# A macaron block on eight cores: one activation load is issued behind the last down-projection load, and the norm work runs after even row blocks

## The chip, the cores and the metric

The kernel runs on the 8 cores of one Trainium2 chip. Each core works on its own 4 of the 32 sequences and exchanges nothing with the others. The time is device microseconds (us) of the slowest core, for one execution of the whole program; the median of several executions is given.

## The reference

What is computed, cut to the structure. `x` is 32 x 2048 x 1024 in float32.

```python
x = x + 0.5 * ffn(layernorm(x), w_gate, w_up, w_down)
x = x + attn(layernorm(x), ...)      # a long convolution, a gate, three 1024x1024 products
x = x + 0.5 * ffn(layernorm(x), w_gate, w_up, w_down)

def ffn(x, w_gate, w_up, w_down):    # HIDDEN = 1024, INNER = 4096
    gate = silu(bitlinear(x, w_gate))
    up = bitlinear(x, w_up)
    return bitlinear(gate * up, w_down)
# bitlinear: activations rounded to 8 bits by the largest magnitude of their row,
# weights rounded to -1, 0, 1 times one scale; then an ordinary product
```

The change touches only the code that both feed-forward layers share.

## The kernel before

The program has four parts in a row, with a fence between them: preparation (the weights are quantized, transposed by DMA and written to DRAM), the first feed-forward layer, the attention-like layer, and the second feed-forward layer. Every engine works off its own list of instructions in the order in which the Python code emits them, and each instruction first waits for the semaphores of what it needs. So the place of an instruction in the code is its place in its engine's queue. "SP" is the engine that issues the loads; the transposes by DMA are issued by ACT, in order between its activations; stores are issued by POOL.

`ffn_phase` does one feed-forward layer. It walks over 16 macro tiles `m` of 512 rows. A macro tile has four row blocks `r` of 128 rows. For each macro tile:

- `buildB(m, oqs)` does the gate and up products, one quarter `oq` of the 4096 inner columns at a time. Each quarter loads two weight slabs of 2 MB (`tg`, `tu`) into two of the four slots of `f_wb`: slots 0 and 1 for quarters 0 and 2, slots 2 and 3 for quarters 1 and 3. Per row block there are 32 matmuls (L552, L553) into a pair of PSUM tensors, then `Silu` on ACT (L556) and the product with the up half on DVE (L558), which frees both PSUM tensors. There are four PSUM tensors, so two row blocks are in flight.
- `rounds(m, r)` quantizes the 4096 inner values of a row block again: a maximum on DVE (L572), four passes ACT (L583) and DVE (L584), then four transposes by DMA into `f_qT`, issued by ACT (L76). It is emitted inside quarter 3 for row blocks 0 and 1, and after it for 2 and 3.
- `twd1` and `twd2` load the two 4 MB halves of the down-projection weight into the same `f_wb`: the first into slots 0 and 1 once quarter 2 has used them, the second into slots 2 and 3 once quarter 3 has.
- `buildC` does the down projection, 64 matmuls per row block (L631), adds the result to the residual tile `f_x` on DVE (L635) and stores it. After row blocks 0 and 1 it also emits `buildA_rt` for the next macro tile: two row blocks each time. `buildA_rt` reads `f_x` (L493 to L497), computes the norm and the 8-bit scale, writes `f_u` (L518) and issues the transpose into `f_q1T`.
- `buildA_load(m + 1)` loads the 2 MB of `x` that `buildA_rt` needs into the other half of `f_x`. It waits for all that still reads the old content of that half.
- `pending_ln` exists in the first feed-forward layer only. It is a list of four deferred jobs per macro tile (`emit_ln`), which compute the norm of the freshly stored rows for the next layer. In quarters 0 and 1 of the next macro tile one of them is popped after every second row block. One job is two reductions on DVE, a square and an identity pass on ACT, some operations on one column, and a store of 256 KB to `ub`.

Of the kernel before, what the change touches and what calls it, by code (L numbers as in the profile page):

```python
# [113 lines left out]
def AP(t, off, dims):  # L114
    return bass.AP(t, off, [list(d) for d in dims])


def build_program(upto='all'):
# [40 lines left out]
    with ctx:  # L159
# [25 lines left out]
        def pair(idx):  # L185
            i = idx % PAIRN[0]
            return pp[i], i

        def ptok(i):
            return [psum_tok[i]] if psum_tok[i] else []  # L190
# [238 lines left out]
        def ffn_phase(src, dst, make_u, tag):  # L429
            MEGA2 = 512  # L430
            NM2 = TC // MEGA2
            RP2 = MEGA2 // 128
            ph = contextlib.ExitStack()
            with ph:
# [25 lines left out]
                pending_ln = []  # L460
# [10 lines left out]
                def bufof(m):  # L471
                    return m % 2

                def stc(m, r):
                    return (m % 2) * 4 + r

                def buildA_load(m):
                    bo = bufof(m) * RP2 * 1024
                    tx = s.dma("sync", AP(s_x, bo, [[2 * RP2 * 1024, 128], [1, RP2 * 1024]]),
                               AP(src, m * 128 * RP2 * 1024, [[RP2 * 1024, 128], [1, RP2 * 1024]]),  # L480
                               xfree[bufof(m)])
                    xfree[bufof(m)] = []
                    state[m] = {"q1T": {}, "prod": {}, "tx": tx}
# [44 lines left out]
                def buildB(m, oqs, rounds_inline=(0, 1, 2, 3)):  # L528
                    bo = bufof(m) * RP2 * 1024
                    st = state[m]  # L530
                    for oq in oqs:
                        sl_g, sl_u = (0, 1) if oq % 2 == 0 else (2, 3)
                        wg_w = [wslot_tok[sl_g]] if wslot_tok[sl_g] else []
                        wu_w = [wslot_tok[sl_u]] if wslot_tok[sl_u] else []
                        tg = s.dma("sync", AP(s_wb, sl_g * 8192, [[4 * 8192, 128], [1, 8192]]),
                                   AP(wgT, oq * 128 * 8192, [[8192, 128], [1, 8192]]), wg_w)
                        tu = s.dma("sync", AP(s_wb, sl_u * 8192, [[4 * 8192, 128], [1, 8192]]),
                                   AP(wuT, oq * 128 * 8192, [[8192, 128], [1, 8192]]), wu_w)
                        for r in range(RP2):
                            c0 = stc(m, r)  # L540
                            pg, pgi = pair(2 * (oq * RP2 + r))
                            pu, pui = pair(2 * (oq * RP2 + r) + 1)
                            mmt = None
                            for j in range(8):
                                lhs = s_q1T[:, bo + r * 1024 + j * 128:bo + r * 1024 + (j + 1) * 128]
                                for half in range(2):
                                    rhs_g = s_wb[:, sl_g * 8192 + j * 1024 + half * 512: sl_g * 8192 + j * 1024 + (half + 1) * 512]
                                    rhs_u = s_wb[:, sl_u * 8192 + j * 1024 + half * 512: sl_u * 8192 + j * 1024 + (half + 1) * 512]
                                    w0 = ([st["q1T"][r], tg, tu] + ptok(pgi) + ptok(pui) + prod_guard.get(m, [])) if (j == 0 and half == 0) else []
                                    if j == 0 and half == 0 and m in prod_guard:  # L550
                                        del prod_guard[m]
                                    mm1 = s.do("tensor", lambda e, l=lhs, rh=rhs_g, p=pg, h=half, j=j: e.matmul(p[:, h * 512:(h + 1) * 512], l, rh, start=(j == 0), stop=(j == 7)), w0, "tv")  # L552
                                    mmt = s.do("tensor", lambda e, l=lhs, rh=rhs_u, p=pu, h=half, j=j: e.matmul(p[:, h * 512:(h + 1) * 512], l, rh, start=(j == 0), stop=(j == 7)), [], "tv")  # L553
                            wslot_tok[sl_g] = mmt
                            wslot_tok[sl_u] = mmt
                            sv1 = s.do("scalar", lambda e, p=pg, c0=c0: e.activation(s_sl[:, :], p[:, :], AF.Silu, scale=st_ag[:, c0:c0 + 1]), [mmt] + ([sl_tok[0]] if sl_tok[0] else []), "sv")  # L556
                            pcol = r * INNER + oq * 1024
                            pv1 = s.do("vector", lambda e, p=pu, c0=c0, pc=pcol: e.scalar_tensor_tensor(out=s_pr[:, pc:pc + 1024], in0=p[:, :], scalar=st_au[:, c0:c0 + 1], in1=s_sl[:, :], op0=ALU.mult, op1=ALU.mult), [sv1], "vv")  # L558
                            sl_tok[0] = pv1
                            st["prod"][r].append(pv1)  # L560
                            psum_tok[pgi] = pv1
                            psum_tok[pui] = pv1
                            if oq == 3 and r in rounds_inline:
                                rounds(m, r)
                            if oq <= 1 and pending_ln and r % 2 == 1:
                                pending_ln.pop(0)()

                def rounds(m, r):
# [86 lines left out]
                    buildA_rt(0, r0_)  # L655
                for m in range(NM2):
                    buildB(m, [0, 1, 2])
                    if m + 1 < NM2:
                        buildA_load(m + 1)
                    twd1 = s.dma("sync", AP(s_wb, 0, [[4 * 8192, 128], [1, 16384]]),  # L660
                                 AP(wdT, 0, [[16384, 128], [1, 16384]]),
                                 [wslot_tok[0], wslot_tok[1]])
                    buildB(m, [3], rounds_inline=(0, 1))
                    twd2 = s.dma("sync", AP(s_wb, 16 * 1024, [[4 * 8192, 128], [1, 16384]]),
                                 AP(wdT, 128 * 16384, [[16384, 128], [1, 16384]]),
                                 [wslot_tok[2], wslot_tok[3]])
                    rounds(m, 2)
                    rounds(m, 3)
                    hooks = {}
                    if m + 1 < NM2:  # L670
                        hooks = {0: [lambda m=m: buildA_rt(m + 1, 0), lambda m=m: buildA_rt(m + 1, 1)],
                                 1: [lambda m=m: buildA_rt(m + 1, 2), lambda m=m: buildA_rt(m + 1, 3)]}
                    buildC(m, twd1, twd2, post_r=hooks)
# [23 lines left out]

        PAIRN[0] = 4
        ffn_phase(x_in, x1b, True, '1')
        if upto == 'p1':  # L700
            _fin(True)
# [213 lines left out]
        if upto == 'p3a':  # L915
            _fin(True)
            return nc

        ffn_phase(x2b, y_out, False, '2')
        _fin()  # L920

# [60 lines left out]
```

How the kernel before makes its waits and increments, by code:

```python
            def body(eng, evs=tuple(evs)):  # L97
                lastw = {}
                for fn, waits, inc, amt in evs:
                    for sname, v in waits:
                        if lastw.get(sname, -1) < v:
                            eng.wait_ge(sems[sname], v)
                            lastw[sname] = v
                    if fn is None:
                        continue
                    ins = fn(eng)
                    if inc is not None:
                        ins.then_inc(sems[inc], amt)
```

## Time and profile before

| | us |
|---|---|
| median of 2 runs | 13072.78 (13063.61 to 13081.95) |
| the profiled execution | 12955.0 |
| its span on the slowest core, core 5 | 12953.5 |
| spans of the eight cores | 12798.9 to 12953.5 |
| first feed-forward layer on core 5, about | 1340 to 5545 |
| second feed-forward layer on core 5, about | 8820 to 12953 |

The two feed-forward layers fill about 8340 of the 12953.5 us: 32 macro tiles of about 260 us each, all with the same course. In a row of the trace the first number is the start in us from the start of the span; "idle before" is the time that the engine stood still just before the instruction, with what ended that wait. PE is the matmul engine, PEclk its granted clock as a share of full speed, SPq and ACTq are DMA issues on the queues of SP and ACT. Of the DMA queues, q1 carries what SP issues, q10 the transposes, and q0 what POOL issues.

### The profile page before, as it was taken

The numbers are of one execution on the slowest core, as the hardware profiler recorded it, in microseconds if no ns is written. First come the engines' busy times: TensorE is split into PE (matmuls) and PEld (weight loads), VectorE is DVE, ScalarE is ACT, GpSimd is POOL, SyncE is SP. The second block draws the span as 40 slices with busy tenths as digits, with TensorE's granted clock in tenths as the row PEclk, the third lists the DMA queues.
The fourth block names the chain that finished last, engine by engine and source line by source line (L and its number), as shares of the span: only waits on it lengthen the run. The fifth ranks groups of instructions, "written<-read, shape, count | busy, mean of one in ns | idle before, by whom it ended". The sixth has DMA issues, their size and how long they took to land. (4 is left out here: it accounts for less than half of the span.)

```text
span 12953.5 us, 91951 instructions; the slowest of 8 cores (12798.9 to 12953.5 us)
## 1 busy us (share of the span) xinstructions
PE 7059.0 (54%) x30210; PEld 3089.2 (24%) x30210; DVE 4471.3 (35%) x8346; ACT 2267.3 (18%) x2093; POOL 439.5 (3%) x646
## 2 busy tenths in 40 slices
PE   0000566666767666633334454445667676667767
PEld 0000223222323232322221111112223232323333
DVE  3331343334334333345451111113333343333333
ACT  1110122222322222200000101111111121122121
POOL 0000000000000000012210000000000000000000
PEclk9999888888888888855556666667878888888888
DMA  2333444445445444422323222223544444444444
GB/s 84 105 104 89 134 140 133 136 132 145 147 138 139 137 132 133 132 88 69 89 68 98 67 59 69 77 60 113 132 121 128 148 138 127 142 132 144 132 138 128
DMA packets 1143405, 1499.00 MB, mean 116 GB/s; under 512 B 1026520, under 2 KB 1026521, under 8 KB 1091996
## 3 DMA queue, kind: packets, MB, share of 16 engines
q1 hardware_dynamic: 72236, 1009.10, 21.1%
q10 hardware_dynamic: 1006912, 250.01, 12.2%
q0 software_dynamic: 63792, 234.00, 6.3%
q8 instruction: 253, 4.15, 0.1%
q14 instruction: 212, 1.74, 0.1%
HBM read 1076.71 MB, written 166.46 MB: 96 GB/s over the span
## 5 line engine op out<-in xcount | busy, mean ns | idle before, releaser
L552 PE MATMUL pp<-f_wb,f_q1T 128*128 128x512 bf16 x8192 | 3271.3, 399 | 2531.7 <-DMA f_wb<-wuT 866.9
L553 PE MATMUL pp<-f_wb,f_q1T 128*128 128x512 bf16 x8192 | 3261.4, 398 | 0.0
L631 PE MATMUL pp<-f_wb,f_qT 128*128 128x512 bf16 x8192 | 1839.7, 389 | 604.1 <-DVE f_pr L558 604.1
L558 DVE SCALAR_TENSOR_TENSOR f_pr<-pp,f_au,f_sl 128x1024 bf16<-128x1024 f32 x512 | 657.6, 1284 | 3408.8 <-ACT f_sl L556 3408.8
L552 PEld LDWEIGHTS pp<-f_wb,f_q1T 128*128 128x128 bf16 x8192 | 834.8, 102 | 3650.8 <-issue 2793.0
L631 PEld LDWEIGHTS pp<-f_wb,f_qT 128*128 128x128 bf16 x8192 | 814.9, 100 | 1628.7 <-issue 721.9
L556 ACT ACTIVATE f_sl<-pp,f_ag 128x1024 bf16<-128x1024 f32 x512 | 571.6, 1116 | 3152.0 <-PE pp L553 2569.2
L553 PEld LDWEIGHTS pp<-f_wb,f_q1T 128*128 128x128 bf16 x8192 | 832.2, 102 | 1050.1 <-issue 185.2
L583 ACT ACTIVATE f_sv<-f_pr,p_mag,f_s 128x1024 f32<-128x1024 bf16 x512 | 636.6, 1243 | 1185.5 <-DVE f_s L575 708.5
L899 PE MATMUL pp<-a_w,a_pT 128*128 128x512 bf16 x1024 | 380.8, 553 | 755.6 <-DMA a_pT<-a_gg 755.6
L880 PE MATMUL pp<-a_w,a_uT 128*128 128x512 bf16 x1024 | 438.9, 429 | 284.6 <-DMA a_cT<-a_cv 214.0
L749 PE MATMUL pp<-c_Ur,c_tp 128*128 128x32 bf16 x2048 | 279.7, 215 | 568.8 <-DMA c_tp<-kpad 545.8
L584 DVE TENSOR_SCALAR f_pr<-f_sv 128x1024 bf16<-128x1024 f32 x512 | 355.4, 694 | 673.0 <-ACT f_sv L583 673.0
L572 DVE TENSOR_REDUCE f_t<-f_pr 128x1 f32<-128x4096 bf16 x128 | 565.2, 4416 | 7.0
L754 DVE CAST c_Ur<-pp 128x32 bf16<-128x32 f32 x2048 | 348.3, 417 | 494.3 <-PE pp L749 492.1
L881 PE MATMUL pp<-a_w,a_cT 128*128 128x512 bf16 x1024 | 437.4, 427 | 0.0
L363 PE MATMUL pp<-w_acc,p_onc 128*1 128x1 f32 x6 | 0.6, 163 | 719.8 <-DVE w_acc L361 719.8
L899 PEld LDWEIGHTS pp<-a_w,a_pT 128*128 128x128 bf16 x1024 | 130.3, 132 | 1006.1 <-issue 993.5
L749 PEld LDWEIGHTS pp<-c_Ur,c_tp 128*128 128x128 bf16 x2048 | 212.5, 104 | 636.8 <-issue 595.9
L882 DVE TENSOR_TENSOR a_t<-pp,a_bb 128x1024 f32<-128x1024 f32 x64 | 78.4, 1225 | 653.4 <-PE pp L881 653.4
L496 ACT ACTIVATE f_sq<-f_x 128x1024 f32<-128x1024 f32 x128 | 135.4, 1058 | 942.4 <-DVE f_m L493 640.1
L902 DVE TENSOR_TENSOR a_t<-pp,a_bb 128x1024 f32<-128x1024 f32 x64 | 78.4, 1225 | 612.5 <-PE pp L899 612.5
(169 smaller groups left out, 4441.2 us busy)
## 6 DMA issues: line engine op xcount, KB each, us to landing
f_wb<-wgT SPq DMA_DIRECT2D x128, 2048.0 KB, 10.0
f_wb<-wuT SPq DMA_DIRECT2D x128, 2048.0 KB, 19.2
f_wb<-wdT SPq DMA_DIRECT2D x64, 4096.0 KB, 12.9
c_tp<-kpad POOLq DMA_DIRECT2D x256, 256.0 KB, 4.0
f_x<-x SPq DMA_DIRECT2D x16, 2048.0 KB, 8.4
x1b<-f_x POOLq DMA_DIRECT2D x64, 512.0 KB, 4.6
a_x<-x1b SPq DMA_DIRECT2D x8, 4096.0 KB, 12.9
x2b<-a_x POOLq DMA_DIRECT2D x64, 512.0 KB, 2.9
```

Of the source, the lines that this page charges most:

```text
L552: mm1 = s.do("tensor", lambda e, l=lhs, rh=rhs_g, p=pg, h=half, j=j: e.matmul(p[:, h * 512:(h + 1) * 512], l, rh, start=(j == 0), stop=(j ...
L553: mmt = s.do("tensor", lambda e, l=lhs, rh=rhs_u, p=pu, h=half, j=j: e.matmul(p[:, h * 512:(h + 1) * 512], l, rh, start=(j == 0), stop=(j ...
L556: sv1 = s.do("scalar", lambda e, p=pg, c0=c0: e.activation(s_sl[:, :], p[:, :], AF.Silu, scale=st_ag[:, c0:c0 + 1]), [mmt] + ([sl_tok[0]] ...
L558: pv1 = s.do("vector", lambda e, p=pu, c0=c0, pc=pcol: e.scalar_tensor_tensor(out=s_pr[:, pc:pc + 1024], in0=p[:, :], scalar=st_au[:, c0:c ...
L572: f1 = s.do("vector", lambda e, c0=c0, r=r: e.reduce_max(st_t1[:, c0:c0 + 1], s_pr[:, r * INNER:(r + 1) * INNER], AX, apply_absolute_value ...
L583: g1 = s.do("scalar", lambda e, pc=pc, c0=c0: e.activation(s_sv[:, :], s_pr[:, pc:pc + 1024], AF.Identity, bias=p_mag[:, 0:1], scale=st_s2 ...
L584: g6 = s.do("vector", lambda e, pc=pc: e.tensor_scalar(out=s_pr[:, pc:pc + 1024], in0=s_sv[:, :], scalar1=-MAGIC, scalar2=None, op0=ALU.ad ...
L631: last_mm = s.do("tensor", lambda e, q=r * 4 + ib, k=k, p=pd, h=half, i2=i2: e.matmul(p[:, h * 512:(h + 1) * 512], s_qTl[q][:, k * 128:(k ...
L749: a = s.do("tensor", lambda e, h=h, buf=buf, hi=hi, pb=pb, off=off: e.matmul(pb[:, off:off + 32], s_tp[:, buf * 1024 + hi * 128:buf * 1024 ...
L880: mmg = s.do("tensor", lambda e, l=lu, p=pG, j=j, h=half: e.matmul(p[:, h * 512:(h + 1) * 512], l, a_w[:, j * 1024 + h * 512:j * 1024 + (h ...
L881: mms_ = s.do("tensor", lambda e, l=lc, p=pS2, j=j, h=half: e.matmul(p[:, h * 512:(h + 1) * 512], l, a_w[:, 8192 + j * 1024 + h * 512:8192 ...
L899: mmf = s.do("tensor", lambda e, q=qs_, p=pF, h=half, j=j: e.matmul(p[:, h * 512:(h + 1) * 512], a_pT[:, q * 1024 + j * 128:q * 1024 + (j ...
```

## The change

Two places are edited in `ffn_phase`. The deferred norm jobs are popped after the even row blocks of quarters 0 and 1 instead of the odd ones. And `buildA_load(m + 1)` is emitted behind `twd2` instead of ahead of `twd1`. The number of instructions and of bytes stays the same.

```diff
@@ -562,7 +562,7 @@
                             psum_tok[pui] = pv1
                             if oq == 3 and r in rounds_inline:
                                 rounds(m, r)
-                            if oq <= 1 and pending_ln and r % 2 == 1:
+                            if oq <= 1 and pending_ln and r % 2 == 0:
                                 pending_ln.pop(0)()
 
                 def rounds(m, r):
@@ -655,8 +655,6 @@
                     buildA_rt(0, r0_)
                 for m in range(NM2):
                     buildB(m, [0, 1, 2])
-                    if m + 1 < NM2:
-                        buildA_load(m + 1)
                     twd1 = s.dma("sync", AP(s_wb, 0, [[4 * 8192, 128], [1, 16384]]),
                                  AP(wdT, 0, [[16384, 128], [1, 16384]]),
                                  [wslot_tok[0], wslot_tok[1]])
@@ -664,6 +662,8 @@
                     twd2 = s.dma("sync", AP(s_wb, 16 * 1024, [[4 * 8192, 128], [1, 16384]]),
                                  AP(wdT, 128 * 16384, [[16384, 128], [1, 16384]]),
                                  [wslot_tok[2], wslot_tok[3]])
+                    if m + 1 < NM2:
+                        buildA_load(m + 1)
                     rounds(m, 2)
                     rounds(m, 3)
                     hooks = {}
```

## Rows read from the trace of the kernel before

**Rows 1.** Who waited for whom, whole execution: total us, times, longest us.
```profile
PE pp L552 <- DMA f_wb<-wuT: 866.9, 46, 34.2
PE pp L631 <- DVE f_pr L558: 604.1, 32, 20.4
PE pp L552 <- DVE f_pr L558: 307.6, 34, 11.1
ACT f_sl L556 <- DMA f_qT<-f_pr: 517.8, 61, 13.9
```

**Rows 2.** The instructions of SP's queue in one macro tile, in order of time.
```profile
1972.99 0.33 SPq L78 DMA_DIRECT2D f_x<-x  x1
1991.54 0.32 SPq L78 DMA_DIRECT2D f_wb<-wdT  x1
...
2055.96 0.32 SPq L78 DMA_DIRECT2D f_wb<-wdT  x1
```

**Rows 3.** Stretches of that macro tile: us, busy per engine, PEclk, DMA share, GB/s.
```profile
1972.90:1991.50 18.60, 18.50 (x86) 8.21 (x84) 3.85 (x3) 4.61 (x4) 0.54 (x1) 1.00 0.35 128
2056.00:2068.50 12.50, 0.00 (x0) 0.00 (x0) 1.80 (x3) 2.48 (x2) 0.00 (x0) 0.69 0.95 346
2068.50:2074.10 5.60, 0.00 (x0) 0.00 (x0) 1.28 (x1) 1.12 (x1) 0.00 (x0) 0.50 0.84 164
2074.10:2131.60 57.50, 57.19 (x256) 25.38 (x256) 37.63 (x69) 18.60 (x17) 1.08 (x2) 0.97 0.43 113
```

**Rows 4.** ACT around the transposes of row blocks 0 and 1, in order of time.
```profile
2038.81 5.40 ACTq L76 DMA_TRANSPOSE f_qT<-f_pr  x4
...
2058.71 12.73 ACTq L76 DMA_TRANSPOSE f_qT<-f_pr  x4
2071.54 1.12 ACT L556 ACTIVATE f_sl<-pp,f_ag 128x1024 bf16<-128x1024 f32 x1 [11.66 <-DMA f_qT<-f_pr]
```

**Rows 5.** DMA queues within 2056.0 to 2068.5: packets, MB, share of 16 engines.
```profile
q1 hardware_dynamic: 143, 4.19, 86.9%
q10 hardware_dynamic: 517, 0.13, 8.2%
```

**Rows 6.** The page's parts 3 and 6: all transposes' packets; loads, count, KB, us to landing.
```profile
q10 hardware_dynamic: 1006912, 250.01, 12.2%
...
f_wb<-wdT SPq DMA_DIRECT2D x64, 4096.0 KB, 12.9
f_x<-x SPq DMA_DIRECT2D x16, 2048.0 KB, 8.4
```

**Rows 7.** DMA within 1363.7 to 1374.5: weight loads beside one transpose, no store.
```profile
DMA packets 711, 4.48 MB, mean 415 GB/s; under 512 B 444, under 2 KB 444, under 8 KB 444
q10 hardware_dynamic: 403, 0.10, 4.5%
```

**Rows 8.** DVE's first read of the next macro tile's `x`.
```profile
2105.36 1.21 DVE L493 TENSOR_REDUCE f_m<-f_x 128x1 f32<-128x1024 f32 x1
```

**Rows 9.** ACT's L556 in quarters 0 and 1, where deferred norm jobs lie between.
```profile
1913.34 1.12 ACT L556 ACTIVATE f_sl<-pp,f_ag 128x1024 bf16<-128x1024 f32 x1
1922.49 1.12 ACT L556 ACTIVATE f_sl<-pp,f_ag 128x1024 bf16<-128x1024 f32 x1 [8.03 <-PE pp L553]
...
1932.74 1.12 ACT L556 ACTIVATE f_sl<-pp,f_ag 128x1024 bf16<-128x1024 f32 x1
1936.30 1.12 ACT L556 ACTIVATE f_sl<-pp,f_ag 128x1024 bf16<-128x1024 f32 x1 [2.45 <-PE pp L553]
```

**Rows 10.** DMA queues within 2131.6 to 2157.5, when a store is in flight too.
```profile
q0 software_dynamic: 131, 0.51, 46.6%
q1 hardware_dynamic: 142, 1.95, 33.0%
```

**Rows 11.** POOL's stores next to the stretch of rows 4, in order of time.
```profile
1973.46 0.54 POOL L78 DMA_DIRECT2D ub<-f_u  x1 [13.27 <-ACT f_u L609]
2106.04 0.54 POOL L78 DMA_DIRECT2D x1b<-f_x  x1 [132.04 <-DVE f_x L635]
```

## The prediction, made before the changed kernel ran

> **What bounds the kernel now.** I first read the busy shares in slices and the chain of waits: the two feed-forward layers take 8340 us of the 12953.5, so 32 macro tiles decide, and PE is their longest engine but not busy throughout. The table of who waited for whom [rows 1] then says where PE stands still. It waits 866.9 us for weight slabs, most of it before quarter 3, and 604.1 us in 32 times, 18.9 us each, before the first matmul of the down projection, for DVE's L558. Next I read one macro tile in order of time. SP issues the activation load at 1972.99, `twd1` at 1991.54, when quarter 2 ends, and `twd2` at 2055.96, when quarter 3 ends [rows 2]. At that moment PE stops and it does nothing until 2074.1; then it runs 57.5 us without a hole through the down projection [rows 3]. So the 18 us after `twd2` is on the path that sets the end, and the question is what ends them.
>
> ACT does. Its queue holds the four transposes of row block 1 ahead of the `Silu` (L556) of row block 2. Undisturbed, four transposes take ACT 5.40 us; after `twd2` they take 12.73 us, and L556 starts at 2071.54 with "DMA f_qT" as its releaser [rows 4]. L558 follows, which frees the PSUM tensors that PE waits for. The DMA queues say why [rows 5]: in the 12.5 us from 2056.0 the 4.19 MB of `twd2` take 86.9% of the engines, and the transposes get 517 packets through. The page counts 1006912 packets [rows 6] in 962 transposes, 1047 each, so the four need about 4190. They run when the load has drained. The `twd2` of all 32 macro tiles have this picture: L556 starts 3 us after the last packet of the load.
>
> **The change part by part.** It adds and removes no instruction, and no byte.
>
> *The activation load leaves its old place.* In the first layer it was issued at 1972.99, in quarter 2, where PE is busy 18.50 of 18.60 us [rows 3]; `twd1` waits for the end of quarter 2 either way, 18.5 us later. In the second layer it stood behind the slabs of quarter 2 and before a stage that waits for nothing of it. Leaving gives 0 us. It could give something only if another transfer of that time were late, and none of the loads behind it can start before 1991.54.
>
> *The activation load arrives behind `twd2`.* SP issues it about 0.4 us after `twd2`: the stores and reads it waits for are long done. It is 2048 KB on the same queue, and the transposes are issued at 2058.7 [rows 4], 2.7 us after `twd2`, so they meet a burst of 6 MB instead of 4. The load drains, then the transposes run, then ACT goes on, then DVE, then PE: every microsecond of added burst is one of added PE wait. How long is 2 MB at the end of a burst? While 4.48 MB flowed beside a transpose, the rate was 415 GB/s [rows 7]: 2.10 MB / 415 GB/s = 5.1 us. Bounds from other rows: 12.9 us for 4096 KB to land less 8.4 us for 2048 KB is 4.5 us [rows 6]; 346 GB/s with the start of the burst in it [rows 5, 3] gives 6.1 us; and the 8.4 us of a load that overlaps nothing is the upper end [rows 6]. I take 5.1 us, because the load is queued directly behind a running one and pays no start of its own. Macro tiles 0 to 14 of each layer have it: 30 x 5.1 = 153 us (135 to 252).
>
> The pages of the Trainium skill give a rate of their own. "DMA: Bandwidth & Descriptors", section "Specifications", puts the HBM limit per core at about 358 GB/s. By that figure 2.10 MB would take 5.9 us, an estimate, and the sum would be 176 us; the row of 415 GB/s is above that limit, and the measurement decides.
>
> *What is late next.* All that follows hangs on the same L556: DVE's maxima and the transposes of blocks 2 and 3, L635, `buildA_rt`, and PE's down projection, whose end lets SP issue the next slabs. They shift together and keep their distances, so no second cost and no recovery. The activation itself is not late: it lands some 20 us after 2055.96, at about 2076, and DVE first reads it at 2105.36 [rows 8], a point that moves to about 2110. That leaves 30 us. SP is not held either, its next slab waits for the down projection. PE's granted clock has already dropped to 0.50 before it resumes [rows 3], the lower of its two levels (1.2 GHz), so a longer pause makes the first matmuls no slower.
>
> *The deferred norm jobs move by one row block.* There are 60 in the first layer's loop. One delays the next L556: 1922.49 to 1932.74 is 10.25 us where a row block of PE takes 6.9, half of 1922.49 to 1936.30 [rows 9]. L558 ends 2.5 us later, so 12.75 us; PE needs those PSUM tensors two row blocks later, 13.8 us (1922.49 to 1936.30). It is hidden with 1 us to spare, before and after, and PE's waits for L558 in L552 number 34 [rows 1], 32 of which lie in quarter 3. New is only a job behind the very first row block, when PE restarts late. L556 there starts at 1913.34, plus 10.25 is 1923.59, 1.1 us after PE would want it at 1922.49 [rows 9]; but PE needs that result only at about 1929.4, and it is there at 1926.1. Cost 0; without that cover 15 x 1.1 = 17 us, inside the range. No gain either: PE never waited for a job.
>
> **Sum.** 12955.0 + 153 = 13108, 1.2% more than the profiled execution. That execution (span 12953.5, 1.5 us around it) was 118 us faster than the median of the runs. On the median the same 1.2% gives 13227 us.
>
> **The rivals.**
>
> *Hidden after all (no change, 13073).* The transposes could slip through between the load's packets, which are half as large as those of `twd2`, so that ACT goes on when it does now. This decides if the four transposes get their 4190 packets while 2 MB drain. Against it: beside loads of just that packet size one transpose got 403 packets through in 10.8 us and needed 1047 [rows 7]. In 5 us that is 190 of the 3700 still open, worth 0.2 us. The Trainium skill has a rule which would bring it about: "DMA: Bandwidth & Descriptors", section "Queues, rings and completion order", says each engine serves its queues in turn, a packet at a time, a packet being several descriptors. Turns alone would share well, but a packet of `twd2` holds an engine for 86.9% x 16 x 12.5 / 143 = 1.2 us and one of a transpose for 0.03 us [rows 5], so with equal turns the transposes still starve; in that sense the trace agrees.
>
> *The slow regime (slower, about 13580).* When a store is in flight beside loads and a transpose, everything crawls: from 2131.6 the slabs moved 1.95 MB in 25.9 us while q0 took 46.6% of the engines for 0.51 MB [rows 10]. If the moved load met that, it would take up to 22 us in place of 5.1, and even 17 us over 30 tiles is 510 us. It needs a store in that window. POOL issues none between 1973.46 and 2106.04 [rows 11], and the same mix without a store kept 415 GB/s [rows 7]. It speaks against it.
>
> *The load costs its full 8.4 us or more (slower, 13330 and up).* This is so when the core that shares the memory is in a burst as well, or when the load starts only after `twd2` is finished. 30 x 8.4 = 252 us is 1.9%. Some `twd2` take 14 us instead of 12.6, so it will happen in some tiles, not in all.
>
> *A gain.* Only if the old place cost something that no row shows. Nothing speaks for it.
>
> **How the numbers follow.** My forecast (a cost of 4.5 to 8.4 us a tile) gets 0.76, hidden after all 0.10, full cost or more 0.08, the slow regime 0.04, a gain 0.02. The point is 13227. The forecast's own range is 13208 to 13325; the runs of before differ by 18 us and the crawling stretches after the down projection vary by 20 us from tile to tile, so I add some room below: 13120 to 13340 leaves out the hidden case, the slow regime, a gain and half of the full cost. About 2% is what a measurement of this kernel can tell from no change; 2% slower begins at 13334. Slower by that: half of the full cost, the slow regime and a tail of the forecast, 0.12. Faster by that: 0.01. Within it: 0.87.
>
> **What would show it.** In the profile of after: SP's load of `f_x` 0.4 us behind the second `f_wb<-wdT`; ACT's four transposes there 17 to 18 us instead of 12.73; PE's waits of L631 for L558 at 604 + 153 = 757 us for 32 times; ACT's waits for "DMA f_qT" at about 670 us; PE's waits for slabs and for L635 as before; the landing of `f_x` at 18 us or more. If L631's wait stays near 604, the hidden case holds. If DVE's first reduction waits for `f_x`, the load is later than I think. If L552 waits for L558 more than 34 times, the norm jobs are the reason.

## The result, and the profile after

| | us |
|---|---|
| kernel before, median of 10 runs | 13024.62 (12904.92 to 13129.43) |
| changed kernel, median of 11 runs | 13193.84 (13074.17 to 13247.35) |
| ratio, after to before | 1.0125, 95% interval 1.0072 to 1.0179 |
| profiled execution, before and after | 12955.0 and 13245.2 |

The changed kernel is slower by 1.25%, a loss clear of noise and under 2%. The prediction was 1.2%. In some executions the cores of one half of the chip show a lower granted clock and the time is some per cent longer; such executions are left out of the ratios, here and below, so a ratio is not always that of the two medians.

The two profiled executions differ by 290 us, more than the medians do (169 us); part of that is the spread between executions, and which part has to be read from the waits. This is the table of who waited for whom in the changed kernel, whole execution: total us, times, longest us. It answers to [rows 1].

```profile
PE pp L552 <- DMA f_wb<-wuT: 854.3, 43, 28.1
PE pp L552 <- DVE f_x L635: 788.2, 30, 34.0
PE pp L631 <- DVE f_pr L558: 745.2, 32, 26.6
ACT f_sl L556 <- DMA f_qT<-f_pr: 663.0, 61, 20.0
DVE f_u L518 <- DMA f_q1T<-f_u: 601.1, 31, 33.4
PE pp L552 <- DVE f_pr L558: 302.5, 34, 10.6
```

PE's wait at the head of the down projection, L631 for L558, has grown by 745.2 - 604.1 = 141 us; ACT's wait for `f_qT` by 663.0 - 517.8 = 145 us. The slabs cost PE what they did, and L552 still waits for L558 in 34 places. These are the slowest core of each execution. The other cores say the same of L631: its wait is 594 to 610 us on the eight cores before and 728 to 762 us after, 602 and 740 us on the average, 137 us apart.

The wait for L635 has grown too on this core, by 76 us, and PE was busy 60 us longer, at a granted clock of 0.790 against 0.802. Neither is shown to be the change's. The wait for L635 belongs to the stretch after the down projection. Over the cores of all executions in which nothing was done to that stretch (before, after, `e1`, `e2`, `e3`, `e5`, `e6`) it lies between 571 and 800 us, and its average over eight cores is 694 us before and 658 us after.

One macro tile in order of time shows the step itself. SP's queue, ACT around the transposes of row block 1, and DVE's first read of the next tile, to be held against [rows 2], [rows 4] and [rows 8]:

```profile
2100.51 0.32 SPq L78 DMA_DIRECT2D f_wb<-wdT  x1
2101.53 0.33 SPq L78 DMA_DIRECT2D f_x<-x  x1
```

```profile
2103.74 16.65 ACTq L76 DMA_TRANSPOSE f_qT<-f_pr  x4
2120.49 1.11 ACT L556 ACTIVATE f_sl<-pp,f_ag 128x1024 bf16<-128x1024 f32 x1 [15.58 <-DMA f_qT<-f_pr]
```

```profile
2154.27 1.21 DVE L493 TENSOR_REDUCE f_m<-f_x 128x1 f32<-128x1024 f32 x1
```

The load now goes out 1.02 us behind `twd2`; over the 30 tiles it is 0.4 to 1.4 us, 0.6 in the median. The same four transposes take ACT 16.65 us in place of 12.73, and L556 starts 20.0 us after `twd2` was issued, 15.6 us before the change. DVE reads the loaded rows 52.7 us after their issue; the page gives 16.9 us to landing, so nobody waits for the load itself:

```profile
f_wb<-wdT SPq DMA_DIRECT2D x64, 4096.0 KB, 12.5
f_x<-x SPq DMA_DIRECT2D x16, 2048.0 KB, 16.9
```

Which part of this holds ACT? In the program L556 waits for L553 and for the L558 before it, and for no transpose. The four instructions that issue the transposes stand ahead of it, and here is how long each takes (times, then ns min/median/max), first before the change, then after it, with the time to landing in us:

```profile
L76 ACTq DMA_TRANSPOSE f_qT<-f_pr x4: 1254/1311/8604, 2058.7 to 2070.2; - x4
DMA to landing us min/median/max: 3.1/7.0/11.2
```

```profile
L76 ACTq DMA_TRANSPOSE f_qT<-f_pr x4: 1255/2224/10692, 2103.7 to 2119.1; - x4
DMA to landing us min/median/max: 3.1/10.2/15.7
```

Three of the four take about 1.3 us each before the change; the second stands for 8.6 us, until 2068.7, which is about when `twd2` has landed (12.9 us after 2055.96). After the change it stands for 10.7 us and the third for 3.1. So ACT is held by the issuing of its own transposes, not by a wait for their result. The last one of before is issued at 2070.2 and takes at least 3.1 us to land, and L556 starts at 2071.54, ahead of that. The "DMA f_qT" that the rows name as the releaser of L556 is what the profile infers.

The DMA queues within 2100.5 to 2118.5 (packets, MB, share of 16 engines) answer to [rows 5]. The burst is 6.29 MB now, and the transposes get 898 of the packets they need through beside it:

```profile
q1 hardware_dynamic: 288, 6.29, 86.7%
q10 hardware_dynamic: 898, 0.23, 9.7%
```

The changed kernel holds its own control. The last macro tile of a layer has no next tile to load for, so nothing follows its `twd2` (issued at 5598.81). There the transposes take what they took before, and L556 starts 15.6 us after `twd2`:

```profile
5601.68 12.64 ACTq L76 DMA_TRANSPOSE f_qT<-f_pr  x4
5614.42 1.11 ACT L556 ACTIVATE f_sl<-pp,f_ag 128x1024 bf16<-128x1024 f32 x1 [11.57 <-DMA f_qT<-f_pr]
```

Over all tiles of core 5 the distance from `twd2` to that L556 has a median of 15.8 us before and 20.0 us in the 30 tiles with the load behind, and a mean of 16.0 and 20.7.

### The profile page after: what moved, and what is told of

Same layout as the page of the kernel before. It is cut to its first block and busy times, and to the rows that moved or that the text cites. A ratio compares the mean times of both kernels' runs of the same rounds, so it can differ in the third digit from the quotient of the medians.

```text
span 13243.7 us, 91951 instructions; the slowest of 8 cores (12970.9 to 13243.7 us)
## 1 busy us (share of the span) xinstructions
PE 7119.3 (54%) x30210; PEld 3104.3 (23%) x30210; DVE 4471.1 (34%) x8346; ACT 2262.8 (17%) x2093; POOL 439.5 (3%) x646
## 5 line engine op out<-in xcount | busy, mean ns | idle before, releaser
L552 PE MATMUL pp<-f_wb,f_q1T 128*128 128x512 bf16 x8192 | 3295.4, 402 | 2617.5 <-DMA f_wb<-wuT 854.3
L553 PE MATMUL pp<-f_wb,f_q1T 128*128 128x512 bf16 x8192 | 3285.3, 401 | 0.0
L631 PE MATMUL pp<-f_wb,f_qT 128*128 128x512 bf16 x8192 | 1843.7, 389 | 745.2 <-DVE f_pr L558 745.2
L558 DVE SCALAR_TENSOR_TENSOR f_pr<-pp,f_au,f_sl 128x1024 bf16<-128x1024 f32 x512 | 657.4, 1284 | 3580.2 <-ACT f_sl L556 3580.2
L552 PEld LDWEIGHTS pp<-f_wb,f_q1T 128*128 128x128 bf16 x8192 | 839.9, 103 | 3751.7 <-issue 2933.3
L631 PEld LDWEIGHTS pp<-f_wb,f_qT 128*128 128x128 bf16 x8192 | 816.1, 100 | 1772.9 <-issue 856.7
L556 ACT ACTIVATE f_sl<-pp,f_ag 128x1024 bf16<-128x1024 f32 x512 | 570.5, 1114 | 3319.8 <-PE pp L553 2592.0
L553 PEld LDWEIGHTS pp<-f_wb,f_q1T 128*128 128x128 bf16 x8192 | 836.5, 102 | 1064.8 <-issue 239.1
L882 DVE TENSOR_TENSOR a_t<-pp,a_bb 128x1024 f32<-128x1024 f32 x64 | 78.4, 1225 | 667.1 <-PE pp L881 667.1
L518 DVE TENSOR_SCALAR f_u<-f_sv 128x1024 bf16<-128x1024 f32 x128 | 88.9, 694 | 618.6 <-DMA f_q1T<-f_u 601.1
## 6 DMA issues: line engine op xcount, KB each, us to landing
f_wb<-wuT SPq DMA_DIRECT2D x128, 2048.0 KB, 16.7
f_x<-x SPq DMA_DIRECT2D x16, 2048.0 KB, 16.9
```

Of the source, the lines that this page charges most:

```text
L631: last_mm = s.do("tensor", lambda e, q=r * 4 + ib, k=k, p=pd, h=half, i2=i2: e.matmul(p[:, h * 512:(h + 1) * 512], s_qTl[q][:, k * 128:(k ...
```

## The experiments

The theory to be tested: the transposes of row block 1 starve (they get little time on the DMA engines) beside whatever SP has queued, ACT stands in its own queue until it has issued them, and PE waits for ACT. The rivals: the norm jobs carry the cost; the late load itself is what somebody waits for; it is the load's presence and not its size; and ACT is slow for a reason of its own. Ratios are to the kernel before, run beside each on the same chip.

### One half of the change at a time

`e1_load_only` is the changed kernel with `r % 2 == 1` kept; `e2_norm_only` is the kernel before with this one line:

```diff
-                            if oq <= 1 and pending_ln and r % 2 == 1:
+                            if oq <= 1 and pending_ln and r % 2 == 0:
```

> Only the activation load moves behind twd2; the norm jobs stay on odd row blocks. Theory (the transposes of row block 1 starve behind 2 MB more, on the path): the whole cost is here, ratio to before about 1.012, the wait of L631 for L558 about 745 us as in the changed kernel, L556 about 20 us after twd2 is issued. Rival (the norm jobs carry the cost): ratio near 1.000. Second rival (the stretches after the down projection carry it): ratio near 1.012 but L631's wait near 604 us.

Measured: ratio 1.0113 (1.0070 to 1.0156). L556 starts 20.1 us after `twd2`, and PE's waits (its slowest core) say where:

```profile
PE pp L631 <- DVE f_pr L558: 746.9, 32, 26.8
```

> Only the norm jobs move to even row blocks; the load stays where it was. Theory: 1.000 within noise, L631's wait near 604 us, L552 waits for L558 in 34 places as before. Rival (norm jobs carry the cost): 1.005 to 1.012 and more waits of L552 for L558 or of PE in quarters 0 and 1.

Measured: ratio 0.9991 (0.9947 to 1.0034), and

```profile
PE pp L631 <- DVE f_pr L558: 600.8, 32, 21.7
PE pp L552 <- DVE f_pr L558: 295.5, 34, 10.8
```

The load alone carries the whole loss; the norm jobs are worth nothing within 0.5% either way. The rival with the norm jobs is out.

### The same load, behind the transposes

`e3_load_waits` keeps the changed kernel and the load's place in SP's queue, but makes it wait for the last L558 of quarter 3.

```diff
                     if m + 1 < NM2:
+                        xfree[bufof(m + 1)].append(state[m]["prod"][RP2 - 1][-1])
                         buildA_load(m + 1)
```

> The changed kernel, but the moved load also waits for the last L558 of quarter 3 (about 20 us after twd2), by which time the transposes of row block 1 are through. Same bytes, same place in the queue. Theory: L556 starts 15.6 to 16 us after twd2 again, L631's wait near 604 us, ratio to before 1.000; the load drains within 8 us and nobody waits for it, DVE reads it 30 us later. Rival (a load that late collides with the transposes of row block 2 or comes too late for DVE): ratio stays near 1.012.

Measured: ratio 0.9987 (0.9948 to 1.0026). SP's queue, ACT and PE's wait:

```profile
2040.38 0.32 SPq L78 DMA_DIRECT2D f_wb<-wdT  x1
2061.38 0.33 SPq L78 DMA_DIRECT2D f_x<-x  x1
```

```profile
2043.25 12.80 ACTq L76 DMA_TRANSPOSE f_qT<-f_pr  x4
2056.15 1.11 ACT L556 ACTIVATE f_sl<-pp,f_ag 128x1024 bf16<-128x1024 f32 x1 [11.73 <-DMA f_qT<-f_pr]
```

```profile
PE pp L631 <- DVE f_pr L558: 603.2, 32, 20.8
```

The load is issued 20 us later than in the changed kernel and the loss is gone: 12.80 us for the transposes, 15.8 us from `twd2` to L556. So being 20 us later does not cost anything; lying beside the transposes does. The old place stays empty here too, so leaving it neither gave nor cost anything that can be measured.

### Half the bytes

`e5_half_moved` splits the load. Row blocks 0 and 1 stay at the old place, 2 and 3 go behind `twd2`. The norm jobs are as before.

```diff
                     buildB(m, [0, 1, 2])
+                    if m + 1 < NM2:
+                        buildA_load(m + 1, 0)     # 1 MB, row blocks 0 and 1
...
                     if m + 1 < NM2:
-                        buildA_load(m + 1)
+                        buildA_load(m + 1, 1)     # 1 MB, row blocks 2 and 3
```

> The activation load is split in two loads of 1 MB: row blocks 0 and 1 at the old place, row blocks 2 and 3 behind twd2; norm jobs as before. A dose test. Theory: half the bytes, half the cost: L556 starts about 18 us after twd2 (15.8 before, 20.1 with the full load behind), L631's wait for L558 about 675 us, ratio about 1.006. Rival (any load behind twd2 costs the same, since it is its presence and not its bytes): L556 at 20 us and 745 us of wait.

Measured: ratio 1.0068 (1.0030 to 1.0105). Its lines are numbered 7 higher from L552 on:

```profile
PE pp L638 <- DVE f_pr L565: 663.0, 32, 23.9
```

604, 663 and 747 us for 0, 1 and 2 MB behind `twd2` on the slowest cores, 602, 677 and 741 us as averages of all eight, and ratios of 1, 1.0068 and 1.0113. The cost goes with the bytes: half the load costs 75 us of wait and the whole load 139. It is the waits that tell the two apart, since the intervals of the ratios overlap. On the slowest core L556 starts 17.3 us after `twd2` by the median over its tiles, and 17.8 us by the mean; on cores 3 and 7 the medians are 18.6 and 18.8 us.

### No load at all

`e6_no_load` is the kernel before with the `f_x` load only for macro tiles 0 and 1 of each layer; the waits on the buffer are kept, on DVE and ACT instead of SP. It computes with what is left in `f_x`, so it leaves out part of the work.

```diff
-                    if m + 1 < NM2:
+                    if m == 0:
                         buildA_load(m + 1)
+                    elif m + 1 < NM2:
...
```

> The kernel before without the activation load for macro tiles 2 to 15 of each layer: DVE and ACT read what is left in f_x, so 28 of 32 loads (59 MB) are left out and the result is not the reference's; all waits for the buffer are kept. It asks what the load costs in its old place. Theory: nothing, ratio 1.000 within noise, L631's wait near 604 us. Rival (the load costs something in quarter 2 too, through memory shared by two cores or slabs that land later): ratio 0.99 to 0.995.

Measured: 12929.03 and 13017.09 us, a mean of 12973.06, against a median of 12994.06 for the kernel before (13 runs). That is a ratio of 0.998; no interval was worked out, and with all four runs the median is 13046.44. The wait is where it was:

```profile
PE pp L631 <- DVE f_pr L558: 609.1, 32, 21.6
```

Two executions can't exclude the half per cent of the rival. Together with `e3`, where the load is gone from the old place and the ratio is 0.9987 (0.9948 to 1.0026), they show no gain from leaving it that could be measured.

### Turning the order around

`e4_twd2_waits` tests the same mechanism from the other side. It is the kernel before, but `twd2` lets the transposes go first.

```diff
-                                 [wslot_tok[2], wslot_tok[3]])
+                                 [wslot_tok[2], wslot_tok[3], state[m]["tbs"][1][-1]])
```

> The kernel before, but twd2 also waits until the last transpose of row block 1 has landed, so the transposes have the DMA engines to themselves. Theory: the four transposes take ACT 5.4 us in place of 12.7, PE is released 7 us earlier, but twd2 is issued about 10 us later and its 12.5 us now end after the first half of row block 0 of the down projection (about 9 us after PE starts); PE gives back some 4 to 6 us there. Gain of 1 to 5 us a tile in 32 tiles, ratio 0.988 to 0.998, L631's wait for L558 down to about 380 us and a new wait of L631 for f_wb<-wdT of 100 to 250 us. Rival (the 12.7 us are ACT's own issue time and not starvation): the transposes still take over 10 us and the ratio is above 1.01.

Measured: ratio 0.9981 (0.9945 to 1.0016). ACT and the waits of its slowest core, core 2:

```profile
2057.48 5.42 ACTq L76 DMA_TRANSPOSE f_qT<-f_pr  x4
```

```profile
PE pp L552 <- DMA f_wb<-wuT: 1047.5, 59, 28.9
DVE f_u L518 <- DMA f_q1T<-f_u: 753.9, 32, 33.0
PE pp L631 <- DVE f_pr L558: 358.5, 32, 12.2
PE pp L631 <- DMA f_wb<-wdT: 109.8, 32, 5.3
```

The four transposes take 5.42 us, and each of their issues 1.3 us:

```profile
L76 ACTq DMA_TRANSPOSE f_qT<-f_pr x4: 1247/1304/1307, 2057.5 to 2061.6; - x4
```

So the 12.7 us came of the load beside them and not of ACT. At the down projection PE gets 605.7 - 358.5 - 109.8 = 137 us back, against core 2 of the kernel before. But the ratio is 0.9981, within noise and just short of the 0.988 to 0.998 expected. The gain goes back elsewhere: the slabs cost 1047.5 us here, where core 2 of the kernel before has 800.3, and L518's wait for `f_q1T` is 753.9 where it has 450.5. Over all eight cores PE's wait for slabs has grown by 171 us, which by itself is more than the 138 us won at the down projection; its wait for L635 is the same, 694 us. My guess at this point was that the down projection now ends earlier against DVE's chain, so that the slabs of quarters 0 and 1 come upon more of the transposes of `f_u`. The next runs test it.

### The same collision at another place

`e9_slab1_waits` is the kernel before with the slabs of quarter 1 held back until the transposes of `f_u` have landed. `e10_slab1_twd2` adds the wait of `twd2`.

```diff
+                        if oq == 1:
+                            wg_w = wg_w + [st["q1T"][RP2 - 1]]
```

> The kernel before, but the slabs of quarter 1 also wait for the last q1T transpose of the macro tile, so they no longer sit on the DMA queues in front of the transposes of f_u. The same collision as behind twd2, at another place. Theory (a transpose starves behind any load that is queued beside it): DVE's wait of L518 for q1T falls from 506 us to under 150 us, PE's wait of L552 for L635 from 713 us to 250 to 400 us, ratio 0.96 to 0.98. Rival (the store of f_x at that time is what slows it, and the slabs do not matter): L518's wait stays above 400 us and the ratio at 1.00; or the slabs come too late for quarter 1 and PE waits for f_wb<-wuT by as much more.

Measured: ratio 0.9588 (0.9432 to 0.9744), from two executions, so the interval is wide. Core 0 of the kernel before, then core 0 of this run (lines 2 higher):

```profile
PE pp L552 <- DVE f_x L635: 635.8, 30, 35.8
```

```profile
DVE f_u L518 <- DMA f_q1T<-f_u: 384.9, 33, 30.6
```

```profile
PE pp L633 <- DVE f_pr L560: 586.0, 32, 18.8
...
PE pp L554 <- DVE f_x L637: 283.2, 29, 13.3
```

```profile
DVE f_u L518 <- DMA f_q1T<-f_u: 12.4, 13, 2.4
```

L518's wait falls from 385 us to 12, PE's for L635 from 636 to 283. The other cores agree: 385 to 544 us before against 6 to 41 for L518. The stores of `f_x` were left as they were. So most of the waiting in that stage comes of the slabs beside the transposes, and a store beside the transposes alone hardly causes any. Slabs and transposes without a store were not tried.

> The same, and twd2 waits for the transposes of row block 1 as well. That wait alone took some 140 us from PE's waits in the down projection but moved the time by 0.2% only, while L518's wait for q1T rose from 506 to 690 us. Theory (the gain was given back to the starved q1T transposes): with them freed the gain stays, ratio to before 0.008 to 0.012 under that of the slab wait alone. Rival (it goes lost elsewhere, in DVE's chain): under 0.004 apart.

Measured: ratio 0.9504 (0.9401 to 0.9607), 0.0084 under the former, but the two intervals overlap. Its waits:

```profile
PE pp L554 <- DMA f_wb<-wuT: 1058.4, 58, 28.9
...
PE pp L633 <- DVE f_pr L560: 353.0, 32, 11.8
...
PE pp L554 <- DVE f_x L637: 154.8, 28, 6.4
```

```profile
DVE f_u L518 <- DMA f_q1T<-f_u: 216.4, 28, 20.4
```

That points the way of the theory: both of PE's waits are now smaller. On cores 0 to 3, the wait of `twd2` wins 134 us at the down projection and 146 us at L635, and loses 197 us at the slabs: 83 us are left, where in `e4` nothing was left. It isn't settled, for L518's wait is 216 us again (12 in `e9`), and the growth of the wait for slabs, about as large as in `e4`, is not what the theory was about. In `e8` below, where quarter 3's slabs no longer cost anything, the 277.1 us of slab wait on the slowest core all lie within 40 us behind the end of a down projection, at the head of the next macro tile; `e7` has 95.1 there. Why these slabs come late was not tested.

### Quarter 3's slabs ahead of `twd1`

The experiments so far say that the order in SP's queue decides who waits. The largest wait of the kernel before is of that kind: the slabs of quarter 3 could start when quarter 1 ends, but they stand behind `twd1`, which waits for the end of quarter 2. `e7_slabs_early` issues them first.

```diff
                     buildB(m, [0, 1, 2])
+                    pre_w[(m, 3)] = slabs(3)      # the two loads of quarter 3
                     if m + 1 < NM2:
                         buildA_load(m + 1)
```

> The kernel before, with the two slabs of quarter 3 issued ahead of the activation load and of twd1, so they start when quarter 1 ends instead of when quarter 2 ends. A burst of 8 MB in which PE waits about 23 us a tile becomes 4 MB that nobody waits for at once. Theory (the place in SP's queue sets who waits): PE's wait of L552 for f_wb<-wuT falls from 867 us to about 150 us, 32 x 22 = 700 us; what comes next is DVE's chain from quarter 3 on, not shortened, so 3 to 5.5% faster, ratio 0.945 to 0.97. Rival (the wait only moves to another place, since DMA or DVE is the true bound): ratio 0.985 or more. Twd1 now drains beside quarter 3's first row block and ends before the transposes of row block 0, 24 us after it.

Measured: ratio 0.9374 (0.9323 to 0.9425), 12195.54 us. PE's wait for the slabs falls from 867 us to

```profile
PE pp L559 <- DMA f_wb<-wuT: 95.1, 14, 10.4
```

That is 772 us less, and the median is 799 us less. Its two other large waits have hardly grown, by 17 and 65 us against the slowest core of before:

```profile
PE pp L638 <- DVE f_pr L565: 620.8, 32, 21.7
PE pp L559 <- DVE f_x L642: 777.3, 30, 37.7
```

PE was also busy for 119 us less (6940.1 and 7059.0). My expectation of 3 to 5.5% was too careful, because it expected DVE's chain to take back part of the gain, and the other waits took back only 82 us.

> The kernel before with the slabs of quarter 3 early and with twd2 waiting for the transposes of row block 1. Theory: the gains of the two add up, one fifth of a per cent from twd2's wait, ratio about 0.002 under that of the slabs alone.

Measured: ratio 0.9344 (0.9298 to 0.9390); 0.003 under the slabs alone, within the intervals.

> The kernel before with all three: slabs of quarter 3 early, twd2 behind the transposes of row block 1, slabs of quarter 1 behind the q1T transposes. Theory: the parts add up, 0.937 for the early slabs less 0.03 to 0.05 for the other two, ratio 0.89 to 0.91. Rival (a common bound is near): 0.925 or more.

Measured: 11691.57 us, median of all 5 runs, against 13089.44 for the kernel before beside it (7 runs), which is 0.893. By the executions that ratios count it is 0.885: 11540.32 and 11568.42 us, a mean of 11554.4, against 13052.4, the mean of five. No interval was worked out for it, but its highest run (11867.81) is far under the lowest of before (12947.13). This version has the three edits `e7`, `e4` and `e9` together and beats both kernels by over 10%; the parts add up, to slightly more than the 0.89 to 0.91 expected.

## Why the prediction was right

**Time.** Forecast 1.2%, range 13120 to 13340, point 13227. Measured 1.25% and 13193.84. The point is 33 us too high because it stood on a median of two runs, 13072.78; ten runs have 13024.62, and 1.2% on that would have been 15 us too low. The ratio is the better test, and it holds. How close the point came is partly luck: the interval of the ratio spans 94 to 233 us.

**The path.** "The load drains, then the transposes run, then ACT goes on, then DVE, then PE" is what the rows of after show in the main, and `e3` and `e5` show that it is the cause: same load, same queue place, no loss when the transposes are past; about half the loss with half the bytes. One link is put too simply. ACT does not go on when the transposes have run, but when it has issued the fourth, while the last is still in flight; what the load stretches is the issuing.

**The price of a tile** was set at 5.1 us and is somewhat less: (745.2 - 604.1) / 30 = 4.7 us in the profile of after, (746.9 - 604.1) / 30 = 4.8 in `e1`, 4.6 over all eight cores of after, and 4.2 by the median distance from `twd2` to L556, 4.7 by the mean. By medians the load lands 0.6 + 16.9 = 17.5 us after `twd2` went out, 4.6 us behind the 12.9 that a load of 4096 KB took [rows 6]. What I left out is that the transposes move a little in the meantime: 898 packets are through at the end of the burst and not 517, 381 more, where I allowed for 190. Undisturbed, 4190 packets take 5.40 us, so 381 are worth 0.5 us, an estimate that would make up the difference. 153 us was forecast, 141 measured in that wait (137 over all cores). 1.25% of the time is 163 us; what is above the wait's growth is inside the interval and was not traced to anything.

**What is late next.** "They shift together and keep their distances" was right for the sum, and too tidy: the wait for L635, behind the down projection, varies by up to 200 us between the cores of one execution, and it has a part in how two single profiles compare (290 us apart: 141 from the change, 76 from that wait, 60 from a longer busy PE). The activation load was not late for anyone: 36 us between landing and first read, where I had 30.

**Leaving the old place gives nothing**: `e3`, and less sharply `e6`. **The norm jobs cost nothing**: `e2`, and the count of 34 waits is unchanged.

**SP's issue** came 0.6 us after `twd2` in the median, up to 1.4, and not 0.4. It made no difference.

**The rivals.** "Hidden after all" fell: with packets this unequal the transposes starve though they get more packets through than the loads. The Trainium skill, "DMA: Bandwidth & Descriptors", section "Queues, rings and completion order", says that each engine serves its queues in turn by packets. The trace bears it out in part: both queues are served in the same 18 us, and 86.7% of the time goes to the loads. But it counts 288 of their packets and 898 of the transposes, so it does not show one for one. "Full cost or more" happened in few tiles. On core 5, 20 of the 30 distances from `twd2` to L556 lie between 19.8 and 20.2 us, the other ten between 21.1 and 23.8, which is up to 8.0 over the 15.8 of before; whether another core's loads did that was not tested. The "slow regime" did not appear behind `twd2`. Its price was also set too low: by the rows it came from, 1.95 MB in 25.9 us, the moved load would take 28 us and not up to 22. I had put its cause down to a store in flight. `e9` leaves the stores alone and takes L518's wait from 385 us to 12, so a store is not enough. Whether it takes part when slabs and transposes also collide was not tried.

## What to carry to other kernels

A load that nobody waits for can still be expensive by what it lies beside. Before moving a large transfer, look at which small transfers share its time on the DMA engines, whether an engine stands behind them in its own queue, and who waits for that engine; if the load has slack, use it to let the small ones pass. And read the loads' queue as a list of waits: a transfer that is ready but stands behind one that is not (here quarter 3's slabs behind `twd1`) cost five times as much as the whole change, 6.3% against 1.25%.

## What was not expected of the hardware

- Four transposes of 128x1024 bf16 take ACT 5.42 us undisturbed, 12.7 us beside 4 MB in 32 KB pieces and 16.7 us beside 6 MB. The time is in the issuing: one of the four issues, the second, stands for 8.6 us beside 4 MB and 10.7 us beside 6 MB, where an undisturbed one takes 1.3. So they hold up ACT's own next instructions, not only the reader of their result.
- The burst of 6.29 MB moved at about the pace of the 4.19 MB alone (86.7% and 86.9% of the engines' time), while the transposes had 9.7% and 8.2%. What the loads lose to the transposes was not measured, since no load of that size was read without them.
- Removing 772 us of PE's waits shortened the program by 799 us although other waits grew by 82 us, since PE was busy for 119 us less. PE's granted clock over the whole span rose from 0.802 (core 5 before) to 0.824 (core 5 in `e7`). That PE restarts less often from its lower level would explain it; it was not shown.
